# Another order table for one kernel: where each engine does its pieces of a pipelined attention and expert stage

## The chip, the cores and the metric

The kernel runs on one core of a Trainium2 chip. The metric is the device time of one execution in microseconds (us), the median of several. Before the change it is 4034.22 us (three runs, 4033.55 to 4038.77).

The core has five engines with an instruction stream each, which run at their own pace and meet only at semaphores: PE (matmul; its weight loads are shown as PEld), DVE (vector), ACT (activation functions), POOL (a second elementwise engine, which does not read PSUM here) and SP, which only issues DMAs. An instruction that waits holds back all that stand behind it on its engine.

## The reference

There are 64 images of 324 rows (196 patches and 128 text rows) with 192 features.

```python
h = tok(x) ; h = concatenate([h, txt], axis=1)          # patch layernorm and 768 -> 192, plus position
h = h + ssm(layernorm(h))                               # scan over 324 steps, 192 x 16 states
h = h + moe(layernorm(h))                               # 128 experts, top 6, plus a shared expert

# ssm: B, C = x @ W_bc.T + b_bc;  delta = softplus((x @ W_1.T + b_1) @ W_d.T + b_d)
#      state = exp(delta * A) * state + delta * B * x ;  y = sum over 16 n of state * C
# moe: choice = sigmoid(x @ Wg.T) + e_bias; top 6; their weights normalised to a sum of 2.5
#      routed: silu(g) * u per expert;  shared = silu(x @ Wsg) * (x @ Wsu) @ Wsd     (928 wide)
```

## The kernel before

There are two phases. Phase 2 (`phase2`, from line 949) goes through the 128 experts: it gathers tokens, multiplies, and adds the rows to the output. The change does not touch it.

Phase 1 does all the rest, for two images (a pair) at a time, so 32 pairs. It is software pipelined: the function `run_bodies` runs a body for i = -2 to 34, and in each body every engine goes through its own list of pieces in `ORDER`. A piece is a name, a lag and a number: `("up_g", 2, 3)` is piece 3 of `up_g` for pair i - 2. So a body works on up to six pairs at different stages:

- `emb_a`, `emb`, `emb_stats`, `emb_scale`: the patch embedding with its layernorm. ACT squares the input (L546) and copies the sums (L552), DVE and ACT find the scale (a first guess by Ln at L524 and Exp at L526, then a Newton step on DVE at L668 to L674).
- `ln1_stats`, `ln1_apply`, `x1_turn`, `bc_values`, `step`, `softplus`: layernorm, transposes, B and C (which go to memory and come back broadcast, as `b_rows` and `c_rows`), and delta. ACT does the Ln and Exp of the first guess again, and softplus as Exp (L641) and Ln (L643).
- `decay`, `fill_b`, `scan`, `fill_c`: for each of 16 states, ACT writes exp(delta * A) into one of two PSUM buffers (L540, three instructions), POOL writes delta * B * x (L494), DVE scans over time (L684) and multiplies by C (L690), and POOL adds up y (L512, L515). A decay needs the PSUM buffer that the `fill_c` two states earlier has left. A `fill_b` needs the `state` buffer that the addition four states earlier has left.
- `resid`, `ln2_stats`, `ln2_apply`, `x2_turn`, `gate`, `choose`, `weigh`, `den`, `factor`, `count`: the residual, the second layernorm (again Ln and Exp on ACT), the router, and a running count of tokens per expert.
- `up_g`, `up_u`, `down_a`, `down`: the shared expert. All `up` pieces write the same PSUM pair `gu_ps`, so they go in turn: PE `up_g` 0, ACT Silu (L655), PE `up_g` 1, ACT Silu, PE `up_u` 0, DVE multiply (L776), PE `up_u` 1, DVE multiply, and then 2 and 3.

ACT's functions lie in tables: Silu in one set, Exp and Ln in others. At each even `up_g` the kernel asks for the Silu set ahead of its wait (L652), and a piece `to_exp` asks for a set that has both Exp and Ln (L657). Wherever a function's set is not the loaded one, the compiler puts a load ahead of the instruction, under that instruction's own line. Such a load copies one set and lasts as long as the rows below show.

SP issues the DMAs in one row: `load_b` and `load_c` in groups of four states (L439, L448), `load_x` (L459), `load_txt` (L462), `store_out` (L466, after `down`), `store_mid` (L470 and L472, after `factor` and `count`), `bc_values` (L454).

Which pair is in work when is fixed by the tables alone; where a body begins in one engine's list has no meaning of its own, only the cyclic order and the lags.

Of the kernel before, what the change touches and what calls it, by code (L numbers as in the profile page):

```python
# [60 lines left out]

ORDER = {
    "pe": (
        ("up_u", 3, 7), ("down_a", 3, 0), ("down", 3, 0), ("up_g", 2, 0), ("down_a", 3, 1), ("down", 3, 1), ("resid", 1, 0), ("down_a", 3, 2),
        ("down", 3, 2), ("resid", 1, 1), ("resid", 1, 2), ("up_g", 2, 1), ("count", 2, 0), ("emb_a", -2, 0), ("count", 2, 1), ("up_u", 2, 0),
        ("emb", -2, 0), ("x2_turn", 1, 0), ("up_u", 2, 1), ("find", 2, 0), ("emb_a", -2, 1), ("up_g", 2, 2), ("x2_turn", 1, 1), ("up_g", 2, 3),
        ("x2_turn", 1, 2), ("up_u", 2, 2), ("emb", -2, 1), ("up_u", 2, 3), ("x1_turn", -1, 0), ("up_g", 2, 4), ("x1_turn", -1, 1), ("up_g", 2, 5),
# [8 lines left out]
        ("up_g", 2, 2), ("x2_turn", 1, 1), ("up_g", 2, 3), ("to_exp", 2, 6), ("x2_turn", 1, 2), ("decay", 0, 8), ("decay", 0, 9),
        ("ln1_apply", -1, 0), ("decay", 0, 10), ("x1_turn", -1, 0), ("emb", -2, 1), ("up_g", 2, 4), ("x1_turn", -1, 1), ("up_g", 2, 5),
        ("x1_turn", -1, 2), ("decay", 0, 11), ("decay", 0, 12), ("bc_values", -1, 0), ("gate", 1, 0), ("decay", 0, 13), ("step", -1, 0),
        ("decay", 0, 14), ("up_g", 2, 6), ("gate", 1, 1), ("up_g", 2, 7), ("to_exp", 2, 2), ("step", -1, 1), ("step", -1, 2)
    ),  # L80
    "dve": (
        ("fill_c", 1, 9), ("scan", 1, 10), ("fill_c", 1, 10), ("up_u", 3, 4), ("scan", 1, 11), ("scan", 1, 12), ("fill_c", 1, 11), ("up_u", 3, 5),
        ("fill_c", 1, 12), ("scan", 1, 13), ("fill_c", 1, 13), ("scan", 1, 14), ("fill_c", 1, 14), ("choose", 2, 0), ("up_u", 3, 6), ("choose", 2, 1),
        ("up_u", 3, 7), ("choose", 2, 2), ("scan", 1, 15), ("weigh", 2, 0), ("fill_c", 1, 15), ("weigh", 2, 1), ("scan", 0, 0), ("factor", 2, 0),
        ("fill_c", 0, 0), ("find_a", 2, 0), ("scan", 0, 1), ("fill_c", 0, 1), ("scan", 0, 2), ("fill_c", 0, 2), ("scan", 0, 3), ("fill_c", 0, 3),
        ("scan", 0, 4), ("ln2_stats", 1, 0), ("scan", 0, 5), ("ln2_apply", 1, 0), ("emb_scale", -1, 0), ("up_u", 2, 0), ("fill_c", 0, 4),
# [1167 lines left out]
```

## Time and profile before

| | |
|---|---|
| median of three runs | 4034.22 us |
| profiled execution | 4034.22 us, span 4032.5 us |
| busy in the span | PE 89%, DVE 77%, POOL 75%, ACT 58% |
| mean granted TensorE clock | 0.961 of full speed |
| 1473.9 to 1559.0 us (one body) | PE 78.05, DVE 75.05, POOL 74.68, ACT 64.22 us busy of 85.10 |

The span falls into a ramp up to about 260 us, the steady bodies of phase 1 up to about 2750 us, their run-out up to about 2990 us, and phase 2. In the steady part four engines are busy for 75% to 92% of the time, so no share of busy time decides: one has to follow who waits for whom within a body. Times of a body are given in the frame of the body that begins with the first `down_a` at 1473.9 us; 85.1 us later the same comes again.

### The profile page before, as it was taken

How to read it: one execution, taken by the hardware profiler on the slowest of the kernel's cores; microseconds unless marked ns; L12 is line 12 of the kernel's file. 1: busy time of each engine (PE TensorE's matmuls, PEld its weight loads, DVE VectorE, ACT ScalarE, POOL GpSimd, SP SyncE). 2: the span in 40 equal slices, each digit the busy share in tenths (PEclk: the TensorE clock that was granted, in tenths of full speed). 3: DMA queues.
4: the chain of work that ended last, by engine and by line, in shares of the span. 5: the costliest groups of instructions: out<-in, count | busy, mean ns of one | idle time of the engine just before them, and what ended most of it. 6: DMA issues, size and time to landing. Idle time of an engine off the chain costs nothing. (4 is left out here: it accounts for less than half of the span.)

```text
span 4032.5 us, 68003 instructions
## 1 busy us (share of the span) xinstructions
PE 3586.6 (89%) x21090; PEld 2727.9 (68%) x21090; DVE 3118.0 (77%) x5556; ACT 2321.2 (58%) x4674; POOL 3004.6 (75%) x1609
## 2 busy tenths in 40 slices
PE   3459999999999999999999999987869999999998
PEld 2346666666666666666666666655548999999997
DVE  1588888888888888888888888888316777777774
ACT  1457777777777777777777777776312222222222
POOL 0698888888888888888888888888105666666665
PEclk7669999999999999999999999999989999999999
DMA  2333333333333333333333333332028888888886
GB/s 68 94 80 98 101 85 98 96 99 100 93 101 82 97 107 101 85 97 96 99 99 94 101 82 98 106 90 68 15 56 202 207 209 208 207 210 206 210 207 137
DMA packets 245497, 472.54 MB, mean 117 GB/s; under 512 B 41692, under 2 KB 164128, under 8 KB 245268
## 3 DMA queue, kind: packets, MB, share of 16 engines
q1 hardware_dynamic: 205840, 429.90, 39.5%
q0 software_dynamic: 36864, 37.98, 6.0%
q10 hardware_dynamic: 2564, 1.82, 0.2%
q8 instruction: 118, 1.93, 0.2%
q14 instruction: 111, 0.91, 0.1%
HBM read 404.99 MB, written 64.56 MB: 116 GB/s over the span
## 5 line engine op out<-in xcount | busy, mean ns | idle before, releaser
L515 POOL TENSOR_TENSOR y<-y,state 128x972 f32<-128x972 f32 x448 | 1022.5, 2282 | 209.0 <-DVE state L690 190.2
L494 POOL TENSOR_TENSOR state<-du,b_rows 128x972 f32<-128x972 f32 x512 | 1158.9, 2280 | 13.0 <-DMA b_rows<-bc_rows 1.4
L684 DVE TENSOR_TENSOR_SCAN ps<-ps,state 128x972 f32<-128x972 f32 x512 | 1113.5, 2180 | 62.1 <-ACT ps L540 30.9
L540 ACT ACTIVATE ps<-delta,a_neg 128x324 f32<-128x324 f32 x1536 | 731.1, 522 | 103.1 <-DVE state L690 88.3
L690 DVE TENSOR_TENSOR state<-ps,c_rows 128x972 f32<-128x972 f32 x512 | 597.3, 1167 | 108.6 <-DMA c_rows<-bc_rows 77.7
L1070 POOL DMA_INDIRECT out_rows<-yo,scatter_idx x256 | 369.5, 1443 | 298.1 <-DVE scatter_idx L1153 239.3
L804 PE MATMUL ps<-ws_d,inter 116*98 116x192 f32 (+1 forms) x3072 | 535.1, 328 | 34.5 <-DVE inter L776 32.8
L804 PEld LDWEIGHTS ps<-ws_d,inter 116*98 116x98 f32 (+1 forms) x3072 | 494.5, 173 | 65.4 <-issue 62.7
L786 PE MATMUL ps<-x2f,ws_g 128*116 128x324 f32 x1024 | 350.6, 467 | 89.1 <-ACT ag L655 65.5
L786 PE MATMUL ps<-x2f,ws_u 128*116 128x324 f32 x1024 | 339.0, 454 | 43.9 <-ACT ag L655 24.3
L1201 PE MATMUL e_ps<-w_down,e_inter 116*96 116x192 f32 x2048 | 354.3, 326 | 0.7 <-DVE yo L1151 0.7
L776 DVE TENSOR_TENSOR inter<-ag,ps 116x648 f32<-116x648 f32 x256 | 211.5, 826 | 184.6 <-PE ps L789 181.4
L1061 POOL DMA_INDIRECT xg<-token_rows,gather_idx x256 | 248.7, 972 | 106.6 <-issue 75.9
L1201 PEld LDWEIGHTS e_ps<-w_down,e_inter 116*96 116x96 f32 x2048 | 322.9, 163 | 1.3 <-issue 1.3
L1132 DVE TENSOR_TENSOR e_inter<-e_ag,e_ps 116x384 f32<-116x384 f32 x256 | 142.0, 555 | 234.7 <-ACT e_ag L1096 231.5
L655 ACT ACTIVATE ag<-ps 116x648 f32<-116x648 f32 x256 | 181.8, 710 | 235.4 <-PE ps L789 233.9
L786 PEld LDWEIGHTS ps<-x2f,ws_g 128*116 128x116 f32 x1024 | 171.8, 184 | 186.8 <-ACT ag L655 85.3
L872 PE MATMUL ps<-w_tok,x_in 128*98 128x194 f32 x1536 | 297.0, 345 | 0.0
L1091 ACT ACTIVATE tw<-logit 96x2 f32<-96x2 f32 x128 | 26.0, 203 | 434.7 <-DVE logit L1141 434.7
L786 PEld LDWEIGHTS ps<-x2f,ws_u 128*116 128x116 f32 x1024 | 169.8, 181 | 150.2 <-ACT ag L655 59.8
L872 PEld LDWEIGHTS ps<-w_tok,x_in 128*98 128x98 f32 x1536 | 254.4, 173 | 3.2
L1187 PE MATMUL e_ps<-xgt,w_lo 128*116 128x192 f32 x1024 | 252.2, 328 | 1.9 <-ACT xgt L1086 1.9
(172 smaller groups left out, 6595.8 us busy)
## 6 DMA issues: line engine op xcount, KB each, us to landing
b_rows<-bc_rows SPq DMA_DIRECT2D x256, 324.0 KB, 5.3
c_rows<-bc_rows SPq DMA_DIRECT2D x256, 324.0 KB, 4.8
w_lo<-in_we_up SPq DMA_DIRECT2D x128, 348.0 KB
w_down<-in_we_down SPq DMA_DIRECT2D x128, 336.0 KB
x_in<-in_x SPq DMA_DIRECT2D x32, 1176.0 KB, 8.1
w_hi<-in_we_up SPq DMA_DIRECT2D x256, 116.0 KB
image_cnt<-running_counts SPq DMA_DIRECT2D x256, 81.0 KB
w_lo<-in_we_up SPq DMA_DIRECT2D x128, 116.0 KB
```

What stands on the lines that cost most here:

```text
L494: nc.gpsimd.tensor_tensor(b.state[n % 4][:], b.du[t.p][:], row, ALU.mult).then_inc(input_ready, 1)
L515: nc.gpsimd.tensor_tensor(y, y, b.state[n % 4][:], ALU.add).then_inc(y_added, 1)
L540: ins = nc.scalar.activation(to[:, c * L:c * L + L], b.delta[t.p][:, c, :], ACT.Exp, scale=b.a_neg[:, c, k:k + 1])
L684: nc.vector.tensor_tensor_scan(s, s, b.state[k % 4][:].rearrange("p a t -> p (a t)"), 0.0, ALU.mult, ALU.add).then_inc(scan_done, 1)
L690: nc.vector.tensor_tensor(b.state[k % 4][:], state_ps[k % 2].rearrange("p (a t) -> p a t", a=3), row, ALU.mult).then_inc(c_used, 1)
L786: nc.tensor.matmul(gu_ps[:, q], weights[:, 0, cols], b.x2f[t.p][:, q, :], start=True, stop=False)
L804: mm = nc.tensor.matmul(sums[0:ROWS[k], D * q:D * q + D], b.inter[:, j, q, OFF[k]:OFF[k] + ROWS[k]], b.ws_d[:, j, :], start=(j == 0), stop ...
L872: mm = nc.tensor.matmul(sums[0:98, 196 * c:196 * c + D + 2], b.x_in[:, k, f, at], b.w_tok[:, f, :], start=(f == 0), stop=(f == PC - 1))
L1061: nc.gpsimd.indirect_dma_start(xg[t.q][:, q, :], None, dram_x, bass.IndirectOffsetOnAxis(ap=gather_idx[t.q][:, q:q + 1], axis=0)).then_inc ...
L1070: nc.gpsimd.indirect_dma_start(out, bass.IndirectOffsetOnAxis(ap=scatter_idx[t.p][:, q:q + 1], axis=0), yo[t.p][:, q, :], None, compute_op ...
L1187: nc.tensor.matmul(g_ps[:, h, f], w_lo[t.q][:, cols], xgt[t.p][:, 0, :], start=(f == 0), stop=False)
L1201: mm = nc.tensor.matmul(down_ps[:, D * q:D * q + D], inter[t.p][:, f // 2, f % 2, HALF * q:HALF * q + HALF], w_down[t.q][:, f, :], start=( ...
```

## The change

Only the table `ORDER` changes. No function, buffer, wait or operation of the kernel's own is added or taken away, except that the `to_exp` requests go from three in a body to one, at another place; so the compiler's own table loads fall elsewhere. Two lines of the ACT table before and two of it after (the rest of the diff is numbers of the same kind):

```diff
-        ("decay", 0, 5), ("up_g", 2, 1), ("count", 2, 0), ("to_exp", 2, 3), ("emb_stats", -1, 0), ("ln2_stats", 1, 0), ("count", 2, 1),
-        ("ln2_apply", 1, 0), ("emb", -2, 0), ("emb_a", -2, 1), ("x2_turn", 1, 0), ("decay", 0, 6), ("ln1_stats", -1, 0), ("decay", 0, 7),
+        ("resid", 1, 2), ("up_g", 2, 1), ("ln2_stats", 1, 0), ("count", 2, 1), ("ln2_apply", 1, 0), ("emb_a", -2, 1), ("emb", -2, 0), ("decay", 0, 6),
+        ("decay", 0, 7), ("x2_turn", 1, 0), ("ln1_stats", -1, 0), ("up_g", 2, 2), ("x2_turn", 1, 1), ("up_g", 2, 3), ("decay", 0, 8),
```

In words, engine by engine. PE: the first `count` goes from behind `up_g` 1 to behind `up_g` 0, and `find` (once in the program) goes later; the rest keeps its order. ACT: `emb_stats` and the first `count` go forward to `up_g` 0, `den` back by three pieces, `ln1_stats` behind decays 6 and 7, `decay` 15 forward to between the last two `step` pieces, two `to_exp` go. DVE: `scan` and `fill_c` are shuffled by one place here and there, `choose` 2 goes behind `scan` 15 and `fill_c` 15, `scan` 1 ahead of `fill_c` 0. POOL: additions and `fill_b` shuffled by a place or two, the end of a pair as c9, b12, c10, b13, c11, b14, c12, c13, b15, c14 (before c9, b12, b13, c10, b14, c11, c12, b15, c13, c14; b and c are `fill_b` and `fill_c`). SP: `load_b` 1 and `load_c` 0 go ahead of the first `store_out`, `load_b` 2 ahead of `store_mid`, `load_txt` behind it.

ACT, from the Silu of `up_g` 1 to the copy of the last state counts. `ag` is the Silu result, `stat` the layernorm's statistics (98x4 of the embedding, 128x6 of the second layernorm), `cnt` the count. Before:

```order
L655 ACT_TABLE_LOAD [waits g_full]
L655 ACTIVATE ag<-ps 116x648 [waits inter_ready]
L584 ACTIVATE cnt<-ps,run 128x324 [waits cnt_stored,work_full]
L657 ACT_TABLE_LOAD
L524 ACTIVATE stat<-stat 98x4 [waits emb_var]
L526 ACTIVATE stat<-stat 98x4 [waits emb_log]
L562 ACTIVATE stat<-mean_var,small 128x6 [waits ln2_mean]
L524 ACTIVATE stat<-stat 128x6 [waits ln2_var]
L526 ACTIVATE stat<-stat 128x6 [waits ln2_log]
L584 ACTIVATE cnt<-ps,run 128x324 [waits work_full]
```

The same place in the change:

```order
L655 ACT_TABLE_LOAD [waits work_free,g_full]
L655 ACTIVATE ag<-ps 116x648 [waits inter_ready]
L562 ACTIVATE stat<-mean_var,small 128x6 [waits ln2_mean]
L524 ACT_TABLE_LOAD
L524 ACTIVATE stat<-stat 128x6 [waits ln2_var]
L526 ACT_TABLE_LOAD
L526 ACTIVATE stat<-stat 128x6 [waits ln2_log]
L584 ACTIVATE cnt<-ps,run 128x324 [waits work_full]
```

The first count and the embedding's statistics have left this place, and one table load has become two: one for Ln, one for Exp.

ACT, some pieces later, from `x2_turn` 0 (L620) to the Silu of `up_g` 2; here `stat` is that of the first layernorm, and L540 are the decays 6 and 7. Before:

```order
L620 ACTIVATE x2f<-ps 128x324 [waits u_full,work_full]
L540 ACTIVATE ps<-delta,a_neg 128x324 [waits c_used]
L540 ACTIVATE ps<-delta,a_neg 128x324 x2
L562 ACTIVATE stat<-mean_var,small 128x6 [waits ln1_mean]
L524 ACTIVATE stat<-stat 128x6 [waits ln1_var]
L526 ACTIVATE stat<-stat 128x6 [waits ln1_log]
L540 ACTIVATE ps<-delta,a_neg 128x324 [waits c_used]
L540 ACTIVATE ps<-delta,a_neg 128x324 x2
L652 ACT_TABLE_LOAD
L655 ACTIVATE ag<-ps 116x648 [waits g_full,inter_ready]
```

The same place in the change:

```order
L540 ACTIVATE ps<-delta,a_neg 128x324 [waits c_used]
L540 ACTIVATE ps<-delta,a_neg 128x324 x2
L540 ACTIVATE ps<-delta,a_neg 128x324 [waits c_used]
L540 ACTIVATE ps<-delta,a_neg 128x324 x2
L620 ACTIVATE x2f<-ps 128x324 [waits u_full,work_full]
L562 ACTIVATE stat<-mean_var,small 128x6 [waits ln1_mean]
L524 ACT_TABLE_LOAD
L524 ACTIVATE stat<-stat 128x6 [waits ln1_var]
L526 ACT_TABLE_LOAD
L526 ACTIVATE stat<-stat 128x6 [waits ln1_log]
L652 ACT_TABLE_LOAD
L655 ACTIVATE ag<-ps 116x648 [waits g_full,inter_ready]
```

Both decays now stand first, and two table loads have come in ahead of the one for Silu.

SP, from the store of B and C to the first output stores. Before:

```order
L454 DMA bc_rows<-bcv 32x2x324 [waits c_used,bcv_ready]
L459 DMA x_in<-in_x 128x2x1176 [waits sums_full]
L439 DMA b_rows0<-bc_rows 64x1296 [waits bc_stored,input_ready]
L439 DMA b_rows0<-bc_rows 64x1296
L466 DMA out_rows<-h2_0 98x2x192 [waits sums_free]
L448 DMA c_rows0<-bc_rows 64x1296 [waits bc_stored,c_used]
L448 DMA c_rows0<-bc_rows 64x1296
L439 DMA b_rows1<-bc_rows 64x1296 [waits input_ready]
```

The same place in the change:

```order
L454 DMA bc_rows<-bcv 32x2x324 [waits c_used,bcv_ready]
L459 DMA x_in<-in_x 128x2x1176 [waits sums_full]
L439 DMA b_rows0<-bc_rows 64x1296 [waits bc_stored,input_ready]
L439 DMA b_rows0<-bc_rows 64x1296
L439 DMA b_rows1<-bc_rows 64x1296 [waits input_ready]
L439 DMA b_rows1<-bc_rows 64x1296
L448 DMA c_rows0<-bc_rows 64x1296 [waits bc_stored,c_used]
L448 DMA c_rows0<-bc_rows 64x1296
L466 DMA out_rows<-h2_0 98x2x192 [waits sums_free] x2
```

The first group of C rows no longer stands behind a store that waits for `down`.

## Rows read from the trace of the kernel before

**Rows 1.** The page: the span, and each engine's busy time (share) and instructions.

```profile
span 4032.5 us, 68003 instructions
PE 3586.6 (89%) x21090; PEld 2727.9 (68%) x21090; DVE 3118.0 (77%) x5556; ACT 2321.2 (58%) x4674; POOL 3004.6 (75%) x1609
```

**Rows 2.** Timeline, SP: start, duration; the first steady body's store of B and C, and the last.

```profile
347.20 0.32 SPq L454 DMA_DIRECT2D bc_rows<-bcv  x1
2736.49 0.32 SPq L454 DMA_DIRECT2D bc_rows<-bcv  x1
```

**Rows 3.** Waits from 1000 to 2000 us: who <- for whom: total us, times, longest.

```profile
PE ps L786 <- ACT ag L655: 32.7, 58, 1.2
DVE state L690 <- DMA c_rows<-bc_rows: 32.2, 12, 3.8
SPq L465 <- ACT h L568: 392.6, 34, 23.0
```

**Rows 4.** Windows A:B: length, busy us (instructions) of each engine, granted clock, DMA share, GB/s.

```profile
1473.90:1501.30 27.40, 26.43 (x160) 23.72 (x160) 23.28 (x28) 16.90 (x33) 25.83 (x13) 1.00 0.37 95
1520.40:1531.50 11.10, 10.48 (x66) 6.66 (x62) 9.38 (x10) 11.05 (x21) 10.88 (x6) 1.00 0.42 100
1538.40:1554.70 16.30, 13.85 (x64) 7.41 (x62) 16.09 (x10) 12.26 (x24) 15.87 (x8) 1.00 0.43 120
```

**Rows 5.** Groups of instructions, 1000 to 2000 us: ACT's table loads: count, busy us, mean ns.

```profile
L652 ACT ACT_TABLE_LOAD x48 | 61.6, 1283 | 0.9
L657 ACT ACT_TABLE_LOAD x35 | 44.9, 1283 | 0.6
L540 ACT ACT_TABLE_LOAD x24 | 30.8, 1283 | 0.4
L655 ACT ACT_TABLE_LOAD x11 | 14.1, 1283 | 0.2
```

**Rows 6.** Timeline, ACT, from `up_g` 1 to `up_g` 2: start, duration, [idle before <-releaser].

```profile
1501.15 1.28 ACT L655 ACT_TABLE_LOAD   x1
...
1503.05 0.52 ACT L584 ACTIVATE cnt<-ps,run 128x324 f32<-128x324 f32 x1
1503.59 1.28 ACT L657 ACT_TABLE_LOAD   x1
1504.89 0.21 ACT L524 ACTIVATE stat<-stat 98x4 f32<-98x4 f32 x1
...
1507.12 2.74 ACT L609 ACTIVATE x<-h,stat 128x192 f32<-128x192 f32 x6 [0.29 <-DVE stat L733]
1510.13 0.50 ACT L552 ACTIVATE emb<-ps 98x392 f32<-98x392 f32 x1 [0.27 <-PE ps L872]
...
1514.35 1.44 ACT L540 ACTIVATE ps<-delta,a_neg 128x324 f32<-128x324 f32 x3 [0.28 <-DVE state L690]
...
1517.42 0.71 ACT L655 ACTIVATE ag<-ps 116x648 f32<-116x648 f32 x1 [0.33 <-PE ps L789]
```

**Rows 7.** Timeline, PE: the first `count`, and `up_g` 3.

```profile
1500.80 0.47 PE L850 MATMUL ps<-upto,mask 98*128 98x324 bf16 x3
...
1518.18 1.35 PE L786 MATMUL ps<-x2f,ws_g 128*116 128x324 f32 x4 [0.44 <-ACT ag L655]
```

**Rows 8.** Timeline, POOL: `fill_b` 14.

```profile
1542.69 2.24 POOL L494 TENSOR_TENSOR state<-du,b_rows 128x972 f32<-128x972 f32 x1
```

**Rows 9.** Timeline, PE: starts after a wait, in four bodies.

```profile
866.73 1.35 PE L786 MATMUL ps<-x2f,ws_g 128*116 128x324 f32 x4 [1.22 <-ACT ag L655]
...
1036.98 2.32 PE L786 MATMUL ps<-x2f,ws_g 128*116 128x324 f32 x4 [1.22 <-ACT ag L655]
...
2724.51 0.47 PE L828 MATMUL ps<-ident,xn 98*128 98x98 f32 x3 [2.10 <-ACT xn L607]
...
2821.77 1.96 PE L786 MATMUL ps<-x2f,ws_g 128*116 128x324 f32 x4 [2.30 <-DVE inter L776]
```

**Rows 10.** Window behind the second of these: the granted clock stands after POOL's busy time.

```profile
1038.00:1040.00 2.00, 2.00 (x7) 0.78 (x5) 1.53 (x2) 0.00 (x0) 2.00 (x2) 0.50 0.02 4
```

More of the change, by code:

```diff
@@ L63 @@
     "pe": (
[L64 to L67, printed above, removed]
@@ L68 @@
-        ("x1_turn", -1, 2), ("up_u", 2, 4), ("bc_values", -1, 0), ("up_u", 2, 5), ("gate", 1, 0), ("step", -1, 0), ("up_g", 2, 6), ("gate", 1, 1),
-        ("up_g", 2, 7), ("step", -1, 1), ("up_u", 2, 6), ("step", -1, 2)
+        ("up_u", 3, 7), ("down_a", 3, 0), ("down", 3, 0), ("up_g", 2, 0), ("count", 2, 0), ("down_a", 3, 1), ("down", 3, 1), ("resid", 1, 0),
+        ("down_a", 3, 2), ("down", 3, 2), ("resid", 1, 1), ("resid", 1, 2), ("up_g", 2, 1), ("count", 2, 1), ("emb_a", -2, 0), ("up_u", 2, 0),
@@ new lines @@
+        ("emb", -2, 0), ("x2_turn", 1, 0), ("up_u", 2, 1), ("emb_a", -2, 1), ("up_g", 2, 2), ("x2_turn", 1, 1), ("up_g", 2, 3), ("x2_turn", 1, 2),
+        ("up_u", 2, 2), ("emb", -2, 1), ("up_u", 2, 3), ("x1_turn", -1, 0), ("up_g", 2, 4), ("x1_turn", -1, 1), ("up_g", 2, 5), ("x1_turn", -1, 2),
+        ("up_u", 2, 4), ("bc_values", -1, 0), ("up_u", 2, 5), ("gate", 1, 0), ("step", -1, 0), ("up_g", 2, 6), ("gate", 1, 1), ("up_g", 2, 7),
+        ("find", 2, 0), ("step", -1, 1), ("up_u", 2, 6), ("step", -1, 2)
@@ L70 @@
     ),
     "act": (
-        ("softplus", 0, 0), ("emb_a", -2, 0), ("decay", 1, 15), ("down", 3, 0), ("decay", 0, 0), ("up_g", 2, 0), ("den", 2, 0), ("decay", 0, 1),
-        ("down", 3, 1), ("decay", 0, 2), ("resid", 1, 0), ("decay", 0, 3), ("down", 3, 2), ("resid", 1, 1), ("decay", 0, 4), ("resid", 1, 2),
-        ("decay", 0, 5), ("up_g", 2, 1), ("count", 2, 0), ("to_exp", 2, 3), ("emb_stats", -1, 0), ("ln2_stats", 1, 0), ("count", 2, 1),
-        ("ln2_apply", 1, 0), ("emb", -2, 0), ("emb_a", -2, 1), ("x2_turn", 1, 0), ("decay", 0, 6), ("ln1_stats", -1, 0), ("decay", 0, 7),
@@ L76 @@
[L76 to L79, printed above, removed]
+        ("emb_a", -2, 0), ("decay", 0, 0), ("down", 3, 0), ("decay", 0, 1), ("count", 2, 0), ("up_g", 2, 0), ("emb_stats", -1, 0), ("down", 3, 1),
@@ new lines @@
+        ("decay", 0, 2), ("resid", 1, 0), ("decay", 0, 3), ("den", 2, 0), ("decay", 0, 4), ("down", 3, 2), ("resid", 1, 1), ("decay", 0, 5),
+        ("resid", 1, 2), ("up_g", 2, 1), ("ln2_stats", 1, 0), ("count", 2, 1), ("ln2_apply", 1, 0), ("emb_a", -2, 1), ("emb", -2, 0), ("decay", 0, 6),
+        ("decay", 0, 7), ("x2_turn", 1, 0), ("ln1_stats", -1, 0), ("up_g", 2, 2), ("x2_turn", 1, 1), ("up_g", 2, 3), ("decay", 0, 8),
+        ("x2_turn", 1, 2), ("ln1_apply", -1, 0), ("decay", 0, 9), ("decay", 0, 10), ("emb", -2, 1), ("x1_turn", -1, 0), ("up_g", 2, 4),
@@ L80 @@
+        ("x1_turn", -1, 1), ("up_g", 2, 5), ("decay", 0, 11), ("x1_turn", -1, 2), ("decay", 0, 12), ("bc_values", -1, 0), ("decay", 0, 13),
+        ("gate", 1, 0), ("step", -1, 0), ("decay", 0, 14), ("up_g", 2, 6), ("gate", 1, 1), ("up_g", 2, 7), ("to_exp", 2, 7), ("step", -1, 1),
+        ("decay", 0, 15), ("step", -1, 2), ("softplus", -1, 0)
     ),
     "dve": (
-        ("fill_c", 1, 9), ("scan", 1, 10), ("fill_c", 1, 10), ("up_u", 3, 4), ("scan", 1, 11), ("scan", 1, 12), ("fill_c", 1, 11), ("up_u", 3, 5),
@@ L83 @@
[L83 to L86, printed above, removed]
@@ L87 @@
-        ("ln1_stats", -1, 0), ("fill_c", 0, 5), ("up_u", 2, 1), ("scan", 0, 6), ("ln1_apply", -1, 0), ("find", 2, 0), ("fill_c", 0, 6),
-        ("scan", 0, 7), ("fill_c", 0, 7), ("up_u", 2, 2), ("scan", 0, 8), ("fill_c", 0, 8), ("up_u", 2, 3), ("scan", 0, 9), ("emb_stats", -2, 0)
+        ("scan", 1, 13), ("scan", 1, 14), ("fill_c", 1, 13), ("choose", 2, 0), ("fill_c", 1, 14), ("up_u", 3, 6), ("choose", 2, 1), ("up_u", 3, 7),
+        ("scan", 1, 15), ("fill_c", 1, 15), ("choose", 2, 2), ("weigh", 2, 0), ("scan", 0, 0), ("scan", 0, 1), ("fill_c", 0, 0), ("weigh", 2, 1),
@@ new lines @@
+        ("fill_c", 0, 1), ("scan", 0, 2), ("fill_c", 0, 2), ("find_a", 2, 0), ("scan", 0, 3), ("fill_c", 0, 3), ("factor", 2, 0), ("scan", 0, 4),
+        ("ln2_stats", 1, 0), ("scan", 0, 5), ("ln2_apply", 1, 0), ("emb_scale", -1, 0), ("up_u", 2, 0), ("fill_c", 0, 4), ("fill_c", 0, 5),
+        ("ln1_stats", -1, 0), ("up_u", 2, 1), ("scan", 0, 6), ("fill_c", 0, 6), ("scan", 0, 7), ("ln1_apply", -1, 0), ("fill_c", 0, 7),
+        ("up_u", 2, 2), ("scan", 0, 8), ("fill_c", 0, 8), ("up_u", 2, 3), ("scan", 0, 9), ("scan", 0, 10), ("fill_c", 0, 9), ("emb_stats", -2, 0),
@@ L89 @@
+        ("fill_c", 0, 10), ("up_u", 2, 4), ("scan", 0, 11), ("fill_c", 0, 11), ("up_u", 2, 5), ("find", 2, 0), ("scan", 0, 12), ("fill_c", 0, 12)
     ),
     "pool": (
-        ("fill_c", 2, 8), ("fill_b", 2, 11), ("fill_c", 2, 9), ("fill_b", 2, 12), ("fill_b", 2, 13), ("fill_c", 2, 10), ("fill_b", 2, 14),
-        ("fill_c", 2, 11), ("fill_c", 2, 12), ("fill_b", 2, 15), ("fill_c", 2, 13), ("fill_c", 2, 14), ("softplus", 1, 0), ("fill_b", 1, 0),
-        ("fill_b", 1, 1), ("fill_c", 2, 15), ("fill_c", 1, 0), ("fill_b", 1, 2), ("fill_b", 1, 3), ("fill_c", 1, 1), ("fill_b", 1, 4),
@@ L94 @@
-        ("fill_b", 1, 5), ("fill_c", 1, 2), ("fill_c", 1, 3), ("fill_b", 1, 6), ("fill_c", 1, 4), ("fill_b", 1, 7), ("fill_b", 1, 8),
-        ("fill_c", 1, 5), ("fill_c", 1, 6), ("fill_c", 1, 7), ("fill_b", 1, 9), ("fill_b", 1, 10)
+        ("fill_b", 2, 9), ("fill_b", 2, 10), ("fill_c", 2, 8), ("fill_b", 2, 11), ("fill_c", 2, 9), ("fill_b", 2, 12), ("fill_c", 2, 10),
+        ("fill_b", 2, 13), ("fill_c", 2, 11), ("fill_b", 2, 14), ("fill_c", 2, 12), ("fill_c", 2, 13), ("fill_b", 2, 15), ("fill_c", 2, 14),
@@ L96 @@
+        ("softplus", 1, 0), ("fill_b", 1, 0), ("fill_b", 1, 1), ("fill_c", 2, 15), ("fill_c", 1, 0), ("fill_b", 1, 2), ("fill_b", 1, 3),
+        ("fill_c", 1, 1), ("fill_b", 1, 4), ("fill_c", 1, 2), ("fill_b", 1, 5), ("fill_b", 1, 6), ("fill_c", 1, 3), ("fill_c", 1, 4),
+        ("fill_b", 1, 7), ("fill_b", 1, 8), ("fill_c", 1, 5), ("fill_c", 1, 6), ("fill_c", 1, 7)
     ),
     "sp": (
-        ("load_x", -2, 0), ("load_b", 0, 0), ("store_out", 3, 0), ("load_c", 0, 0), ("load_b", 0, 1), ("store_out", 3, 1), ("store_out", 3, 2),
@@ L99 @@
-        ("load_c", 0, 1), ("load_txt", -1, 0), ("store_mid", 2, 0), ("load_b", 0, 2), ("load_b", 0, 3), ("load_c", 0, 2), ("load_c", 0, 3),
+        ("load_x", -2, 0), ("load_b", 0, 0), ("load_b", 0, 1), ("load_c", 0, 0), ("store_out", 3, 0), ("store_out", 3, 1), ("store_out", 3, 2),
+        ("load_c", 0, 1), ("load_b", 0, 2), ("store_mid", 2, 0), ("load_txt", -1, 0), ("load_b", 0, 3), ("load_c", 0, 2), ("load_c", 0, 3),
         ("bc_values", -1, 0)
```

## The prediction

> **What bounds the kernel now.** I read the page first, to see that no engine is full: PE is busy for 89% of the 4032.5 us, DVE for 77%, POOL for 75% [rows 1]. The starts of the store of B and C give the period: from 347.20 to 2736.49 us there are 28 bodies, so 2389.3 / 28 = 85.3 us each [rows 2]. Then the waits, windows and timelines of one body tell who sets it. Followed back from one start of `down` to the one before, the chain is this:
>
> - 1473.9 to 1501.3: PE, busy 26.43 of 27.40 us [rows 4]. Nothing but PE's own work: `down`, `resid`, `up_g` 0 and 1.
> - 1501.3 to 1518.2: PE and ACT side by side. ACT waits four times for about 0.3 us, together 0.29 + 0.27 + 0.28 + 0.33 = 1.17 us [rows 6]; the last is for PE. The Silu of `up_g` 2 starts at 1517.42, and PE has nothing else until it is done: `up_g` 3 starts after a wait of 0.44 us [rows 7]. So here both are on the path, ACT with slack only in those waits.
> - 1520.4 to 1531.5: ACT, busy 11.05 of 11.10 us [rows 4], up to the Silu of `up_g` 4.
> - 1538.4 to 1554.7: DVE, busy 16.09 of 16.30 us [rows 4], between its products for `up_u` 4 and 6; then PE and DVE in turn to the next `down`.
>
> What the waits also show: in 1000 to 2000 us DVE stands 32.2 us in 12 waits for the first C rows [rows 3], 2.7 us a body. SP held that load behind a store that waits for ACT's copy of `down` (392.6 us in 34 waits, up to 23.0) [rows 3]. It is DVE's largest single wait, but it lies in the stretch that PE bounds, and DVE waits for PE again afterwards. It has slack there that the change only makes larger.
>
> **The change part by part.**
>
> *Table loads.* In 1000 to 2000 us, with 11.75 bodies, ACT loads 48 + 35 + 24 + 11 = 118 tables, 10 a body, at 1283 ns [rows 5]. The order of the change shows 14 in a body: with `to_exp` gone, each Ln and each Exp of the three first guesses stands behind the other's or Silu's set and gets its own load. Three of the four added lie between `up_g` 1 and `up_g` 2, on the path. That stretch, from the load at 1501.15 to the Silu at 1517.42, is 16.27 us [rows 6]. In it come four loads, 4 x 1.283 = 5.13 us. Out go the load at 1503.59 (1.28), the first count (1503.05 to 1503.59, 0.54) and the embedding's Ln and Exp (0.35, from 1504.89, by their starts) [rows 6]. Net 5.13 - 1.28 - 0.54 - 0.35 = 2.96 us. Of ACT's idle time 0.27, 0.28 and 0.33 can absorb it, 0.88 us; the 0.29 cannot, since it is DVE's answer to ACT's own Exp. Left are 2.08. The first load waits for PE's `up_g` 1; the first count (0.47, its successor could start 0.31 behind it) [rows 7] now precedes it on PE, and ACT, which was late there by about 0.3, no longer is: +0.1. So the Silu of `up_g` 2 comes 2.2 us later, and PE, which already waited 0.44, sits about 2 us idle. Behind it stands ACT's full stretch to `up_g` 4, with the same contents in another order, so nothing is made good. Bounds: 1.3 us, if 0.9 more is found in what I take for fixed spacing; 2.96 if none of the waits absorbs.
>
> *emb_stats with its two loads* moves behind `up_g` 0. There ACT waits for `down` while PE is full (ACT 16.90 of 27.40 us busy) [rows 4], so 0 us. Without that cover it would be 2 x 1.283 + 0.35 = 2.9, less the load that `up_g` 0 needed behind it anyway, 1.6.
>
> *The C rows.* The load now comes before the stores, though behind `load_b` 1, which waits for POOL's last `fill_b`; it no longer waits for `down`, and DVE's 2.7 us go. Next late there is ACT: DVE must have ACT's copy of `resid` for `ln2_stats`, and ACT that of PE. Worth 0 us.
>
> *DVE's shuffle.* Between the products for `up_u` 4 and 6 both orders hold the same pieces: scans and fills 11 to 14, one product, `choose` 0. Two scans in a row save 0.1 to 0.2, a wait for a decay may cost as much: 0.
>
> *POOL's tail.* `fill_b` 14 (2.24 us, from 1542.69) [rows 8] ended at 1544.9, well ahead of its scan. It now stands behind six operations of 2.3 us counted from `fill_c` 9, and ends about when scan 14 could start, on DVE's full stretch. 0 to 0.5; I take 0.2.
>
> *Decay 15 between the steps* delays softplus by 0.4 us; the decay of the next pair's state 0 and the copy of `down` 0 follow it, and PE needs that copy only behind `up_g` 0 and the count, over a microsecond later. 0 us. *load_txt* now waits for the counts; it arrives a microsecond or two before `ln1_stats` asks for it: 0, or up to 1 if a transfer is slow.
>
> *The clock.* The same 1.22 us wait of PE in each body is followed by four matmuls of 1.35 us in one body (866.73) and of 2.32 in another (1036.98) [rows 9], where the granted clock behind it is 0.50 [rows 10], the lower of the two levels, 1.2 GHz for 2.4. That is 7 of the 23 such rows. After a 2.10 us wait it did not fall, after 2.30 it did (1.96 against 1.35) [rows 9]. The new wait of 2 us is longer than 1.22 and lies where PE's result is waited for: a fall there costs the 0.97 of these four and about 0.6 of the next four. Bounds 0 and 1.6 a body; with a fall in some four bodies of ten I take 0.6.
>
> *Sum.* 2.2 + 0.2 + 0.6 = 3.0 us a body. It holds in bodies that have both `up_g` (i from 2) and `ln1_stats` (i up to 30): 29 bodies, 87 us. In the first two bodies PE is not the bound and the earlier C rows may give 1 to 3 us; in the last three the extra load costs about 1. Together -1. The profiled execution took 4034.22 us, 1.7 more than its span, and is the median: 4034.2 + 86 = 4120 us.
>
> A rule of the Trainium skill speaks of the same operation ("ScalarE: Activation LUTs", Table sets: the hidden batching unit): Ln and then Exp need one load, from the set that has both. The order of the change shows a load ahead of each. By the rule the stretch would gain two loads less, -2.57, and the body would stay as it was; the loads that stand in the order decide, so I do not give this weight.
>
> **The rivals.**
>
> *The C rows were the bound (faster).* If DVE is what sets the period, through a chain DVE, PE `down`, ACT's copy, SP, DMA, DVE, then 2.7 us of wait a body go, and 29 x 2.7 = 78 us: 3956 us. For it: this loop closes, and DVE is busy for 77% of the span [rows 1]. Against: DVE waits for PE behind it. It decides where the loads on ACT stay hidden.
>
> *Hidden anyway (no change).* ACT is busy 58% of the span [rows 1] and 5 us more a body would fit by the sum: 4034 us. Against: the stretch with 11.05 of 11.10 us [rows 4] right behind it, and PE's 32.7 us of waits for the Silu [rows 3].
>
> *Each load costs more than its row.* If every switch also drained the engine for about as long as it lasts, four loads and not one less would weigh double: about 3.85 us more in the stretch, 29 x 3.85 = 112 us on top, 4232 us. Against: the load at 1501.15 ends at 1502.43 and the second row behind it starts 1.90 after it, 1.28 and most of a Silu [rows 6]. The Trainium skill ("ScalarE: Activation LUTs", What ACT_TABLE_LOAD costs) has 1283 ns and a drain of about 1380 ns for each switch; the trace agrees with the first number, and shows no gap for the second.
>
> *Half of it.* PE makes good some of the 2.2 us and the clock does not fall: 1.2 us a body, 4069 us.
>
> **How the numbers follow.** Forecast 0.68, half of it 0.12, drained loads 0.03, hidden 0.06, C rows the bound 0.11. What this kernel's measurement can tell from no change is about 0.2%, 8 us. Faster 0.11, same 0.06, slower 0.83. The forecast's own range is 4034 + 29 x (1.5 to 4.0), 4077 to 4150; to hold eight in ten I go down to the half case, 4055, and up to 4155.
>
> **What the changed profile would show.** Period 88.3 us between stores of B and C. 14 table loads a body, L524 and L526 among them. PE's wait for the Silu before `up_g` 3 about 2 us, and slower matmuls behind it in some bodies. No DVE wait for C rows. PE as busy as before in microseconds, its share lower. The forecast is wrong if the period is 86 or less, or if the added wait stands elsewhere, at `ln1_stats` or scan 14.

## The result, and the profile after

The changed kernel takes 4130.06 us (median of four runs, 4125.36 to 4130.94), the kernel before 4036.11 us in the runs beside it. The ratio is 1.023, with a 95% interval of 1.0212 to 1.0248: slower by 94 us. The forecast was 4120 us, within 4055 to 4155.

The profiled execution took 4126.63 us. Its page begins as follows (answers to [rows 1]):

```profile
span 4124.9 us, 68118 instructions
PE 3595.9 (87%) x21090; PEld 2728.9 (66%) x21090; DVE 3053.9 (74%) x5556; ACT 2459.3 (60%) x4789; POOL 3015.5 (73%) x1609
```

The store of B and C on SP in the first and the last steady body (timeline: start, duration; answers to [rows 2]):

```profile
344.24 0.32 SPq L454 DMA_DIRECT2D bc_rows<-bcv  x1
...
2825.70 0.32 SPq L454 DMA_DIRECT2D bc_rows<-bcv  x1
```

That is 2481.46 / 28 = 88.62 us a body, against 85.33. The 92.4 us between the two spans lie almost wholly there: 92.2 in these 28 bodies. The first bodies are 3.0 us shorter (344.24 against 347.20). The run-out, which here and below is the time from the last of these stores to the end of the last row of L804 (`down`), is 4.2 us longer (266.0 against 261.8). The rest is 1.0 shorter.

Where in a body? The stretch between `up_g` 1 and `up_g` 2 on ACT (timeline: start, duration, idle before and its releaser; answers to [rows 6]):

```profile
1539.72 1.28 ACT L655 ACT_TABLE_LOAD   x1 [1.39 <-PE ps L789]
...
1541.93 1.28 ACT L524 ACT_TABLE_LOAD   x1
1543.22 0.21 ACT L524 ACTIVATE stat<-stat 128x6 f32<-128x6 f32 x1
1543.45 1.28 ACT L526 ACT_TABLE_LOAD   x1
...
1546.07 2.74 ACT L609 ACTIVATE x<-h,stat 128x192 f32<-128x192 f32 x6 [0.29 <-DVE stat L733]
...
1553.63 1.28 ACT L524 ACT_TABLE_LOAD   x1
...
1555.15 1.28 ACT L526 ACT_TABLE_LOAD   x1
...
1556.67 1.28 ACT L652 ACT_TABLE_LOAD   x1
1557.96 0.71 ACT L655 ACTIVATE ag<-ps 116x648 f32<-116x648 f32 x1
```

Only 0.29 us of idle time is left behind the first load, and the stretch is now 18.24 us long (1539.72 to 1557.96) against 16.27. The next lines show what PE does behind that Silu (timeline; answers to [rows 7, 9]), first in a body in which the clock held, then in this one, where it fell; then comes a window of that fall (columns as in [rows 4]: the clock is the third number from the end):

```profile
672.99 1.35 PE L786 MATMUL ps<-x2f,ws_g 128*116 128x324 f32 x4 [1.93 <-ACT ag L655]
...
1558.73 2.40 PE L786 MATMUL ps<-x2f,ws_g 128*116 128x324 f32 x4 [2.03 <-ACT ag L655]
1561.06 1.40 PE L789 MATMUL ps<-x2f,ws_g 64*116 64x324 f32 x4
```

```profile
1560.00:1562.00 2.00, 2.00 (x7) 0.63 (x5) 1.46 (x4) 0.00 (x0) 1.77 (x2) 0.50 0.69 153
```

PE waits 2.03 us, and then eight matmuls take 3.65 us (1558.73 to 1562.38) in place of 2.01 (672.99 to 675.00), at a granted clock of 0.50. Of the 27 such rows from 408.10 to 2712.51, 25 have four matmuls that take 1.74 us or more together; in one (584.71) only the four behind them are slow (1.38 us for 0.81), and in one (672.99) the clock did not fall at all.

The waits from 1000 to 2000 us (who <- for whom: total us, times, longest; answers to [rows 3]):

```profile
PE ps L786 <- ACT ag L655: 47.3, 54, 2.0
PE ps L878 <- ACT xf L615: 11.3, 11, 1.0
DVE inter L776 <- PE ps L789: 95.3, 66, 4.1
SPq L465 <- ACT h L568: 236.0, 34, 7.6
```

PE's wait for the Silu has grown from 32.7 to 47.3 us, and DVE's for PE is 95.3, its largest; the wait for C rows has gone from DVE's list. A new one of 1.0 us a body stands ahead of `bc_values`. The table loads in the same millisecond (count | busy us, mean ns; answers to [rows 5]):

```profile
L652 ACT ACT_TABLE_LOAD x44 | 56.5, 1283 | 0.8
L524 ACT ACT_TABLE_LOAD x35 | 44.9, 1283 | 0.6
L526 ACT ACT_TABLE_LOAD x35 | 44.9, 1283 | 0.6
L540 ACT ACT_TABLE_LOAD x22 | 28.2, 1283 | 0.4
L655 ACT ACT_TABLE_LOAD x12 | 15.4, 1283 | 16.4 <-PE ps L789 16.4
L657 ACT ACT_TABLE_LOAD x11 | 14.1, 1283 | 0.2
```

159 loads in 1000 / 88.62 = 11.28 bodies: 14.1 a body.

### The profile page after: what moved, and what is told of

Its sections match the earlier page's. It is cut to its first block and busy times, and to the rows that moved or that the text cites. A ratio compares the mean times of both kernels' runs of the same rounds, so it can differ in the third digit from the quotient of the medians.

```text
span 4124.9 us, 68118 instructions
## 1 busy us (share of the span) xinstructions
PE 3595.9 (87%) x21090; PEld 2728.9 (66%) x21090; DVE 3053.9 (74%) x5556; ACT 2459.3 (60%) x4789; POOL 3015.5 (73%) x1609
## 5 line engine op out<-in xcount | busy, mean ns | idle before, releaser
L494 POOL TENSOR_TENSOR state<-du,b_rows 128x972 f32<-128x972 f32 x512 | 1171.2, 2302 | 27.8 <-DMA b_rows<-bc_rows 20.7
L540 ACT ACTIVATE ps<-delta,a_neg 128x324 f32<-128x324 f32 x1536 | 730.4, 521 | 227.6 <-POOL delta L505 129.0
L804 PE MATMUL ps<-ws_d,inter 116*98 116x192 f32 (+1 forms) x3072 | 533.5, 327 | 34.5 <-DVE inter L776 32.8
L804 PEld LDWEIGHTS ps<-ws_d,inter 116*98 116x98 f32 (+1 forms) x3072 | 494.6, 173 | 51.3 <-issue 48.6
L786 PE MATMUL ps<-x2f,ws_g 128*116 128x324 f32 x1024 | 367.2, 485 | 139.5 <-ACT ag L655 115.1
L786 PE MATMUL ps<-x2f,ws_u 128*116 128x324 f32 x1024 | 337.7, 453 | 39.6 <-ACT ag L655 25.2
L786 PEld LDWEIGHTS ps<-x2f,ws_g 128*116 128x116 f32 x1024 | 178.4, 191 | 240.7 <-ACT ag L655 136.3
L786 PEld LDWEIGHTS ps<-x2f,ws_u 128*116 128x116 f32 x1024 | 171.3, 181 | 146.2 <-ACT ag L655 62.5
L1096 ACT ACTIVATE e_ag<-e_ps 116x384 f32<-116x384 f32 x256 | 125.5, 490 | 219.3 <-PE e_ps L1193 209.8
```

Of the source, the lines that this page charges most:

```text
L494: nc.gpsimd.tensor_tensor(b.state[n % 4][:], b.du[t.p][:], row, ALU.mult).then_inc(input_ready, 1)
L540: ins = nc.scalar.activation(to[:, c * L:c * L + L], b.delta[t.p][:, c, :], ACT.Exp, scale=b.a_neg[:, c, k:k + 1])
L786: nc.tensor.matmul(gu_ps[:, q], weights[:, 0, cols], b.x2f[t.p][:, q, :], start=True, stop=False)
L804: mm = nc.tensor.matmul(sums[0:ROWS[k], D * q:D * q + D], b.inter[:, j, q, OFF[k]:OFF[k] + ROWS[k]], b.ws_d[:, j, :], start=(j == 0), stop ...
```

## Experiments

The period below is always taken as above, from the store of B and C in the fourth body that has one to the last, over 28 bodies.

**The tables joined again.** The changed order, with three requests added to ACT's list:

```diff
-        ("up_g", 2, 0), ("emb_stats", -1, 0)
+        ("up_g", 2, 0), ("to_exp", 2, 0), ("emb_stats", -1, 0)
-        ("up_g", 2, 1), ("ln2_stats", 1, 0)
+        ("up_g", 2, 1), ("to_exp", 2, 1), ("ln2_stats", 1, 0)
-        ("up_g", 2, 3), ("decay", 0, 8)
+        ("up_g", 2, 3), ("to_exp", 2, 3), ("decay", 0, 8)
```

> The changed order with three requests for the joint Exp and Ln set put back on ACT (behind up_g 0, 1 and 3), nothing else: 10 table loads a body in place of 14, one in place of four between the first load behind up_g 1 and the one for Silu ahead of up_g 2. Theory (the loads are the cost, the rest of the new order is neutral): the stretch loses 3 x 1.28 us and PE bounds it again, its 2 us wait ahead of up_g 3 and the lower clock behind it go, period 85.0 us between stores of B and C, time about 4025 us, a little below the kernel before for its better first bodies. Rival (the order itself costs, by decay 11 ahead of x1_turn 2 or decay 15 between the steps): the period stays at 86.5 or more, 4065 us or more.

Measured: 4034.67 us, ratio to before 1.0004 (0.9994 to 1.0013). The period is 85.08 us, by these two stores of B and C:

```profile
343.24 0.32 SPq L454 DMA_DIRECT2D bc_rows<-bcv  x1
...
2725.61 0.32 SPq L454 DMA_DIRECT2D bc_rows<-bcv  x1
```

From the waits of PE, 1000 to 2000 us:

```profile
PE ps L878 <- ACT xf L615: 12.4, 12, 1.0
```

So the three requests take away the whole loss, and the 3.3 us a body that the change added lie in the table loads and what follows from them. The rest of the new order, with its 1.0 us wait ahead of `bc_values`, costs nothing in the steady bodies when taken as a whole. The time was 10 us above my 4025 all the same; where these went is shown with the run-out, below.

**The tables split in the order of before.** The other way round: nothing but two requests taken out of the kernel before.

```diff
-        ("count", 2, 0), ("to_exp", 2, 3), ("emb_stats", -1, 0)
+        ("count", 2, 0), ("emb_stats", -1, 0)
-        ("up_g", 2, 3), ("to_exp", 2, 6), ("x2_turn", 1, 2)
+        ("up_g", 2, 3), ("x2_turn", 1, 2)
```

> The order of before with two of its three requests for the joint set taken out, nothing else. By the order 15 loads a body; between up_g 1 and up_g 2 six (three pairs of Ln and Exp) in place of one, as the embedding's statistics still stand there. Theory: 5 x 1.28 = 6.4 us more, less 0.9 of idle time, 5.5 us a body later, and 1.6 for the lower clock in nearly every body in place of 0.35: period about 92.1 us, 4034 + 29 x 6.8 = 4230 us. Rival (loads are mostly hidden, the shuffle of the pieces made the change slow): below 4080 us.

Measured: 4237.86 us (two runs), ratio 1.0511 (1.0492 to 1.053), 8 us from the 4230 expected. From the waits of PE and of DVE, 1000 to 2000 us:

```profile
PE ps L830 <- ACT x L609: 41.8, 11, 4.2
...
DVE ps L668 <- ACT stat L526: 50.9, 11, 5.1
```

With six loads in the stretch PE already waits for the layernorm's output, 3.8 us a body, and DVE 4.6 us for the first guess. No piece of the order was moved here, and it costs over twice what the whole change does.

**PE kept busy in the new wait.** The changed kernel, with two pieces more on PE, each a matmul of 324 and one of 162 columns:

```diff
-        ("up_g", 2, 2), ("x2_turn", 1, 1)
+        ("up_g", 2, 2), ("warm", 2, 0), ("warm", 2, 1), ("x2_turn", 1, 1)
```

> The changed kernel, with two pairs of matmuls of 324 and 162 columns, whose results are never read, put on PE between up_g 2 and x2_turn 1, where PE then waits 2.03 us for the Silu. They should fill about 1.5 us of that wait. ACT, DVE, POOL and SP keep their orders. Theory (PE's clock falls after the wait and costs 1.5 us a body on the path): the matmuls of up_g 3 take 1.35 us and not 2.4, period 88.6 - 1.5 = 87.1 us, time about 4085 us, although PE does more. Rival (the slower matmuls of up_g 3 are hidden, or the clock falls all the same): 4125 us or more.

Measured: 4099.43 us, ratio 1.0168 (1.0152 to 1.0183). By the medians this is 31 us less than the changed kernel (29 by the two profiled executions), with more work on PE; 45 were expected. Timeline of PE between `up_g` 2 and `up_g` 3:

```profile
1537.58 0.81 PE L855 MATMUL ps<-w_tok,ident 128*128 128x324 f32 x2
1538.23 0.44 PE L856 MATMUL ps<-w_tok,ident 128*128 128x162 f32 x2
1538.72 0.81 PE L855 MATMUL ps<-w_tok,ident 128*128 128x324 f32 x2
1539.37 0.44 PE L856 MATMUL ps<-w_tok,ident 128*128 128x162 f32 x2
1539.87 0.50 PE L830 MATMUL ps<-ident,x 98*128 98x98 f32 x3
1540.21 1.25 PE L786 MATMUL ps<-x2f,ws_g 128*116 128x324 f32 x4
1541.39 0.81 PE L789 MATMUL ps<-x2f,ws_g 64*116 64x324 f32 x4
```

The wait is filled and `up_g` 3 runs at full speed (1.25 and 0.81 us). The period is (2784.13 - 343.02) / 28 = 87.18 us, 1.44 less: the clock's part of the loss in a body. Of what is missing against the expectation, 12 us lie in the run-out, which took 278.4 us and not 266.0. Most of that is its first body, from one `down_a` to the next: 93.45 us at a mean granted clock of 0.85, where the changed kernel has 84.90 at 0.96. Why the clock fell more there was not tested.

**The C rows early, alone.** The kernel before, with SP's list as in the change at this one place:

```diff
-        ("load_b", 0, 0), ("store_out", 3, 0), ("load_c", 0, 0), ("load_b", 0, 1)
+        ("load_b", 0, 0), ("load_b", 0, 1), ("load_c", 0, 0), ("store_out", 3, 0)
```

> The order of before with only SP's list changed as the change has it there: load_b 1 and load_c 0 ahead of the first store of the output. Theory (the wait for the first C rows lies in slack): DVE's 2.7 us a body in that wait go, PE's waits stay, the period stays 85.3 us and the time within 0.2% of 4036 us. Rival (DVE was the bound): 2.7 us a body less, about 3958 us.

Measured: 4034.17 us, ratio 1.0005 (0.9996 to 1.0014). The waits of DVE, 1000 to 2000 us:

```profile
DVE inter L776 <- PE ps L789: 46.2, 54, 1.5
DVE ps L684 <- ACT ps L540: 38.1, 29, 1.8
```

DVE's 32.2 us for C rows are gone [rows 3], and in their place it waits 38.1 us for ACT's decays, where it waited 8.9 before; its wait for PE is as it was (46.2 against 45.8). A wait of 2.7 us a body, the longest single one of an engine that is busy for 77% of the span, was worth nothing.

**One load less, on the path and off it.** Two kernels, each the changed one with one request more, so 13 loads a body in place of 14.

```diff
-        ("x2_turn", 1, 0), ("ln1_stats", -1, 0)
+        ("x2_turn", 1, 0), ("to_exp", 2, 1), ("ln1_stats", -1, 0)
```

> The changed kernel with one request for the joint set put ahead of ln1_stats on ACT: 13 table loads a body in place of 14, and the one less lies between up_g 1 and up_g 2, on the path. Theory: the Silu of up_g 2 comes 1.28 us earlier, PE waits 0.75 us ahead of up_g 3 in place of 2.03, and after so short a wait its clock does not fall (1.35 us and not 2.4 for the four matmuls): 1.28 + 1.5 us less a body, period about 85.9 us, time about 4050 us. So one load is worth twice its length. Rival (the clock has another cause): 1.28 us less a body, 4094 us.

```diff
-        ("up_g", 2, 0), ("emb_stats", -1, 0)
+        ("up_g", 2, 0), ("to_exp", 2, 0), ("emb_stats", -1, 0)
```

> The changed kernel with one request for the joint set put behind up_g 0 on ACT: 13 table loads a body as well, but the one less lies where ACT waits for down and resid. Theory: worth nothing, period 88.6 us, time 4130 us. Rival (ACT's sum of work is what counts): the same gain as with the load less on the path.

Measured: 4051.19 us on the path (ratio 1.004, 1.0025 to 1.0056) and 4133.95 us off it (1.0249, 1.0233 to 1.0265). PE at `up_g` 3 in the first of them:

```profile
1524.12 1.35 PE L786 MATMUL ps<-x2f,ws_g 128*116 128x324 f32 x4 [0.79 <-ACT ag L655]
```

One load of 1.28 us less, and the body is (2749.36 - 345.29) / 28 = 85.86 us, 2.76 less: the wait is 0.79 us and not 2.03, and the four matmuls behind it are back at 1.35 us. One load taken away behind `up_g` 0 instead leaves the period at (2827.40 - 346.02) / 28 = 88.62 us. This pair says most clearly that the place of a load counts and not the number of loads.

**The turn first.** The kernel with the tables joined, and the copy of `x1_turn` 2 ahead of decay 11 on ACT, which takes away the 1.0 us wait ahead of `bc_values`:

```diff
-        ("decay", 0, 11), ("x1_turn", -1, 2)
+        ("x1_turn", -1, 2), ("decay", 0, 11)
```

> The changed order with the tables joined (three requests put back), and on ACT x1_turn 2 ahead of decay 11, as before the change. The trace with joined tables has PE waiting 1.03 us a body for that copy, and DVE waiting 1.16 us for PE at up_u 6. Theory: PE is on the path there and gains about 0.5 us a body before DVE's fill 12 and decay 14 bound it: period 84.6 us, time about 4022 us, faster than both kernels by 0.3%. Rival (it lies in slack, DVE's row of scans bounds that stretch as before the change): 4034 us.

Measured: 4035.89 us, ratio 1.0005 (0.9995 to 1.0015), so no gain where 0.3% was expected. The wait is gone from PE's list, though one ahead of `step` (L884) grew from 0.64 to 1.01 us, and the period is (2719.33 - 343.25) / 28 = 84.86 us against 85.08. Two bodies in which the clock held, with the tables joined and then with the turn first as well, and the start at which it fell in the body that follows the second:

```profile
1109.82 0.32 SPq L454 DMA_DIRECT2D bc_rows<-bcv  x1
1194.65 0.32 SPq L454 DMA_DIRECT2D bc_rows<-bcv  x1
```

```profile
1191.42 0.32 SPq L454 DMA_DIRECT2D bc_rows<-bcv  x1
1275.83 0.32 SPq L454 DMA_DIRECT2D bc_rows<-bcv  x1
...
1279.05 0.81 PE L884 MATMUL ps<-bcv,wd 32*128 32x324 f32 x2 [1.01 <-ACT gt L649]
1279.79 2.51 PE L786 MATMUL ps<-x2f,ws_g 128*116 128x324 f32 x4
```

Such a body takes 84.83 us with the tables joined and 84.41 with the turn first (and 85.0 before). So the wait was not wholly in slack: without it a body in which the clock holds is 0.4 us shorter, near the 0.5 that I had expected. But by the slow rows of L786 the clock fell in 15 of the 28 bodies and not in 5, in 14 of them right behind that wait of 1.01 us, and the mean granted clock of the runs is 0.954 to 0.960 and not 0.961 to 0.968. That takes back half of the gain in the steady bodies, and the median shows none of the rest. That the longer wait ahead of `step` is the cause was not tested.

**The run-out.** The kernels with joined tables have the shortest bodies and only tie with the kernel before. Their run-out is longer: 272.3 us with the tables joined, 273.1 with the turn first, against 261.8. Most of this is its first body, from one `down_a` to the next. The windows of that body, in the kernel before and then with the turn first (columns as in [rows 4]):

```profile
2754.65:2836.23 81.58, 64.08 (x317) 42.23 (x318) 70.20 (x83) 52.20 (x97) 74.42 (x34) 0.96 0.29 74
```

```profile
2737.63:2827.26 89.63, 69.87 (x318) 44.27 (x318) 67.55 (x83) 50.81 (x94) 74.86 (x34) 0.87 0.26 63
```

The body is 8.05 us longer. PE is busy for 5.8 us more with the same work, at a granted clock of 0.87 and not 0.96.

To the kernel with the turn first I added idle matmuls on PE in the run-out alone:

```diff
-        ("emb", -2, 0), ("x2_turn", 1, 0)
+        ("emb", -2, 0), ("warm", 1, 0), ("warm", 1, 1), ("warm", 1, 2), ("warm", 1, 3), ("x2_turn", 1, 0)
-        ("up_g", 2, 6), ("gate", 1, 1)
+        ("up_g", 2, 6), ("warm", 1, 4), ("warm", 1, 5), ("gate", 1, 1)
...
-    todo = [x for x in SCHEDULE[engine] if (PAIRS - 1 if x[0] in ("find_a", "find") else 0) <= i - x[1] < PAIRS]
+    todo = [x for x in SCHEDULE[engine] if (PAIRS - 1 if x[0] in ("find_a", "find") else PAIRS - 2 if x[0] == "warm" else 0) <= i - x[1] < PAIRS]
```

> The kernel with the tables joined and x1_turn 2 first on ACT, plus idle matmuls on PE in the three bodies of the run-out alone (four pairs ahead of x2_turn 0, two ahead of gate 1), whose results are never read. That kernel has the shortest steady period (84.9 us) and yet ties with the kernel before, since its run-out from the last store of B and C to the last down takes 273 us and not 262, with the granted clock down to 0.80 to 0.89 in 100 of them. Theory (the lost time there is the clock's, after waits of 3 to 4 us): the clock stays near full, the run-out takes 263 to 267 us, the time is 6 to 10 us below that kernel's, about 4027 us. Rival (the run-out is longer because its order is, and the clock is a sideshow, or the clock falls whatever stands in the waits): 273 us again or more, and no gain.

Measured: 4029.05 us, ratio 0.9986 (0.9977 to 0.9995), just faster than the kernel before and the fastest of the study. The idle matmuls ran in two bodies and not in three as expected, since the pieces have lag 1. Windows of the run-out without them, then with them (the granted clock is the third number from the end):

```profile
2769.00:2794.00 25.00, 16.45 (x64) 7.82 (x62) 17.16 (x19) 15.73 (x32) 19.51 (x9) 0.80 0.39 94
...
2819.00:2844.00 25.00, 23.04 (x117) 17.81 (x116) 10.98 (x27) 6.77 (x11) 5.44 (x3) 0.86 0.04 13
```

```profile
2773.00:2798.00 25.00, 19.22 (x86) 9.31 (x82) 19.28 (x20) 17.64 (x36) 20.55 (x10) 0.97 0.38 98
...
2823.00:2848.00 25.00, 23.05 (x136) 20.25 (x137) 10.98 (x27) 6.80 (x11) 6.96 (x4) 1.00 0.05 13
```

The run-out took 2993.5 - 2723.8 = 269.7 us and not 273.1, where 263 to 267 were expected; its first body took 85.61 us in place of 89.63. So the idle matmuls gave back 3.4 us of the run-out, and 7.9 against the kernel before remain and were not taken apart. The medians stand 6.8 us apart (4035.89 and 4029.05), more than the run-out shows. The steady bodies are the same in both kernels, and yet their profiles give periods of 85.11 and 84.86 us: 0.25 us is what one profile of each cannot tell.

## Why the prediction held, and where its sizes were off

The direction and the place were right: the path through PE, ACT, DVE and PE as read from the rows; the table loads between `up_g` 1 and `up_g` 2 as the cause; a wait of about 2 us ahead of `up_g` 3 (2.03); 14 loads a body; a period of 88.3 us (88.62); nothing gained from the C rows. Both experiments on the loads alone bear this out, in both directions. Step by step:

- *The stretch.* Forecast 2.2 us later. The Silu of `up_g` 2 stands 45.49 us behind the start of `down_a` (1512.47 to 1557.96) and stood 43.54 behind it before (1473.88 to 1517.42), so 1.95. The 0.1 for the moved count was not there: the first load starts 27.25 us behind that `down_a`, and 27.27 before. The idle time that I let absorb 0.88 us did vanish; the 0.29 behind DVE stayed.
- *The clock.* This is the term that was mis-sized: 0.6 us a body, from a fall in four bodies of ten, where 26 of 27 fell. From one Silu to the next, `up_g` 2 to 3, is 4.60 us (1557.96 to 1562.56) against 2.95, so 1.65 where it fell, and filling the wait gave back 1.44 on average. On the other side the falls of before [rows 9], 7 in 23 bodies behind the 1.22 us wait, are gone: that wait, ahead of `up_g` 7, is 1.02 now, and none of its 29 rows shows one. The forecast left this term out. The mean body of before is 85.33 us and one in which the clock held 85.0, so it is worth about 0.33 us. 1.95 + 1.65 - 0.33 = 3.27 us, against the measured 3.29.
- *From `up_g` 3's Silu on.* Forecast: nothing made good. The Silu of `up_g` 4 follows that of 3 after 11.21 us, in both; the product for `up_u` 4 to the next `down_a` is 21.57 us in both. DVE's shuffle was worth 0, as forecast.
- *POOL's tail.* Forecast 0.2 us, measured 0. The piece stands behind five operations counted from `fill_c` 9, not six. In the timelines of POOL and DVE `fill_b` 14 ends at 1501.2, and scans 13 and 14 run without a gap from 1499.76, the second from about 1501.9:

```profile
1498.96 2.25 POOL L494 TENSOR_TENSOR state<-du,b_rows 128x972 f32<-128x972 f32 x1
...
1499.76 4.25 DVE L684 TENSOR_TENSOR_SCAN ps<-ps,state 128x972 f32<-128x972 f32 x2
```

- *Decay 15 between the steps.* Forecast 0, and 0 on the path, but it is more in the engines: ACT waits 4.08 us in each body for POOL's part of softplus, and DVE 2.23 us in every second body for the first `fill_b`, all in the stretch that PE bounds (timelines of ACT and DVE).

```profile
1518.08 1.44 ACT L540 ACTIVATE ps<-delta,a_neg 128x324 f32<-128x324 f32 x3 [4.08 <-POOL delta L505]
...
1521.23 4.36 DVE L684 TENSOR_TENSOR_SCAN ps<-ps,state 128x972 f32<-128x972 f32 x2 [2.23 <-POOL state L494]
```

- *emb_stats with its two loads.* Forecast hidden; the kernel with one of these loads less shows 88.62 us as well.
- *A step that was left out.* Decay 11 ahead of `x1_turn` 2 holds back PE's `bc_values` by 1.0 us a body. I had not counted it. The kernel with the turn first shows that 0.4 us of it are on the path where the clock holds (84.83 against 84.41 us). Between the changed kernel and the one before it does not show as a loss: the stretch in which it lies, from the product for `up_u` 4 on, is 21.57 us in both. What in the new order makes it good was not tested.
- *Ends.* Forecast -1 us together; measured 3.0 less in the first bodies, 4.2 more in the run-out. In the first two bodies of the run-out PE waits 5.09 and 5.88 us for the layernorm's output. Before, it waited 2.36 us for the count and 1.65 for that output in the first, 0.90 and 3.28 in the second.
- *The sum.* Forecast 3.0 us a body, measured 3.29. It came this close partly by luck: the clock was short by 0.7 net (0.6 against 1.65 - 0.33), and the stretch and POOL's tail were 0.45 too much.

The rivals fell each by its own run: the C rows as the bound (the kernel with only them moved ties with before), loads hidden anyway (no), half of it (no). The rival by which each switch costs about double falls by the rows above: the Ln at 1543.22 starts 0.01 us behind the end of its load, the load at 1543.45 some 0.02 behind the Ln before it. The Trainium skill ("ScalarE: Activation LUTs", What ACT_TABLE_LOAD costs) states 1283 ns for a load and about 1380 ns for a drain with every switch: the trace agrees with the first to the nanosecond, and for the second it has no gap in any of these rows, so here the measurement decides. The same page (Table sets: the hidden batching unit) has Ln and then Exp on one load; that is so in this kernel where the joint set is requested, and where it is not, the rows at 1541.93 and 1543.45 show one load for each.

## What to carry to other kernels

When a schedule is moved about, list the table loads that the compiler will place and where they fall: a request for a set that has both functions, or its absence, weighs more than all of the reordering. Price a load, or a wait, by its place: the same 1.28 us were worth 2.8 us a body on the path and nothing 30 us earlier. A wait taken away can also come back as a lower clock, as with the turn first: compare bodies in which the clock held with each other. And where a change makes the matmul engine wait longer ahead of work on the path, look in the trace for what its clock did after waits of that length; idle matmuls in the wait are worth trying.

## What the runs showed of the hardware

The same wait of PE leads to a fall of its clock in some bodies and not in others. Before the change it fell behind 1.22 us ahead of `up_g` 7 in 7 of 23 rows; after it, behind 1.02 us at the same place, in none of 29. Ahead of `up_g` 3 it fell behind 2.03 us in 26 of 27 rows, and behind 0.78 to 0.80 us, with one load less on the path, in none of 28. Where it fell, the eight matmuls behind the 2.03 us took 3.65 us and not 2.01 (1558.73). With two pairs of idle matmuls in that wait it did not fall there. In the kernel with one load less behind `up_g` 0 it fell behind 23 of 27 such waits, in two of them only after the first four matmuls.

The length of the one wait ahead does not decide alone: with the turn first the clock fell in 14 of 28 bodies right behind the wait of 1.01 us ahead of `step`, as at 1279.79, while it never fell behind the 1.02 us ahead of `up_g` 7. From the four starts in [rows 9] I had expected about four bodies in ten; a wait longer by 0.8 us than one behind which it fell in 7 of 23 made it nearly every body. What in between decides, the runs do not show.
